# Routing stage of a five-stage transformer kernel: centring by matrix, the low part by TensorE, the last gates in the experts' bodies

## The edit

The norm no longer centres its tokens: the matrix I - 1/64 is multiplied into the experts' first weights and the router at the start of the stage, and stands in the residual's matrix (`c_stack`). VectorE takes the variance from the sum and from the sum of the squares, which ScalarE makes from `h` itself; GpSimd adds two operations per group. TensorE turns each group by a matmul with the identity, accumulates minus the rounded high part into the same bank (`deduct`), and ScalarE copies what is left as the low part. ScalarE also keeps an unrounded copy (`full`), which the router scores in one pass instead of two. The last quarter's logits are kept, and its gates are made in the bodies 0 to 3 of the experts; gates are stored in 4 transfers per quarter instead of 16, and each group's are loaded in two instead of one. The gate steps become functions of their own, otherwise as they were. Eight warm-up matmuls stand at the end of the routing stage and 6 at the start of the experts, instead of 16 there.

```diff
-                    (P["stack_raw"][:, :], A["c_stack"]),
+                    (P["stack_raw"][:, :], A["c_stack"]), (P["centre"][:, :], A["c_centre"]),
...
+class Choice:
...
+def choice_top(nc, dve, C, P, k, logits):
+    at = logits.rearrange("p (b e) -> p b e", e=NE)
+    choice_step(dve, C, k, 1, nc.vector.tensor_reduce(C.top[:, :], at, axis=AX_X, op=ALU.max))
+    choice_step(dve, C, k, 2, nc.vector.tensor_tensor(by_expert(C.below), at, over(C.top[:, :], NE), ALU.subtract))
+    choice_first(nc, dve, C, P, k, 3, C.first)
...
+def choice_weights(nc, act, C, k):
+    act.wait_ge(C.step_done, k * STEPS + GAP)
+    nc.scalar.activation(C.warp[:, :], C.gap[:, :], ACT.Tanh, scale=0.5).then_inc(C.gap_warped, 1)
+    act.wait_ge(C.gap_warped, k + 1)
+    for sign, to in ((-0.5, C.weight[0]), (0.5, C.weight[1])):
+        nc.scalar.activation(to[:, :], C.warp[:, :], ACT.Identity, scale=sign, bias=C.half[:, 0:1]).then_inc(C.weighed, 1)
+
...
+def choice_store(queue, C, P, k, quarter, part, which):
+    n = QB // GB // 2
+    for i in range(2):
+        at = quarter * 2 * n + i * n
+        queue.dma_start(P["gates"][which, at:at + n].rearrange("g e b t -> (g e b) t"),
+                        part[k % 2][:, i * T:(i + 1) * T].bitcast(F32)).then_inc(P["gates_stored"][quarter], 16)
...
 def route(nc, sb, pb, sem, A, P):
...
             @block.vector
             def _(dve):
...
+                def moments(t):
+                    q = t % 2
+                    if t >= 2:
+                        dve.wait_ge(normed, t - 1)
+                    nc.vector.tensor_reduce(total[q][:, :], group(t), axis=AX_X, op=ALU.add).then_inc(summed, 1)
+                    dve.wait_ge(summed, t + 1)
+                    nc.vector.scalar_tensor_tensor(out=mean_square[q][:, :], in0=total[q][:, :], scalar=-1.0 / D,
+                                                   in1=total[q][:, :], op0=ALU.mult,
+                                                   op1=ALU.mult).then_inc(mean_squared, 1)
+                    dve.wait_ge(squared, t + 1)
+                    nc.vector.tensor_reduce(power[q][:, :], halves(square[q][:, :], RB), axis=AX_X,
+                                            op=ALU.add).then_inc(power_ready, 1)
+
+                def scale(t):
+                    q = t % 2
+                    dve.wait_ge(rstd_ready, t + 1)
+                    if t >= 2:
+                        dve.wait_ge(turned, t - 1)
+                    nc.vector.scalar_tensor_tensor(out=halves(scaled[q][:, :], RB), in0=group(t), scalar=float(D) ** 0.5,
+                                                   in1=over(rstd[q][:, :], D), op0=ALU.mult,
+                                                   op1=ALU.mult).then_inc(normed, 1)
+
...
                 for t in range(NRG + 1):
                     if t < NRG:
-                        if t >= 2:
-                            dve.wait_ge(L.normed, t - 1)
-                        norm_centre(nc, dve, L, group(t), t, t % 2)
-                    if t + 1 < NRG:
-                        norm_sum(nc, dve, L, group(t + 1), (t + 1) % 2)
-                    if t >= 2:
-                        rest(t - 2)
+                        moments(t)
                     if t >= 10 and t % PER == 2:
...
-                        take_top(t // PER - 1)
+                        k = t // PER - 1
+                        dve.wait_ge(scored, (k + 1) * PER)
+                        choice_top(nc, dve, C, P, k, ps_logit[k][0:T, 0:QB * NE])
...
+                        choice_next(nc, dve, C, P, t // PER - 1)
+                    if t >= 8 and t % PER == 0:
+                        choice_weigh(nc, dve, C, t // PER - 2)
+                    if t == 1:
+                        dve.wait_ge(weights_copied, 2)
+                        nc.vector.tensor_tensor(P["up_low"][:, :], ps_gates[0][:, :], P["up_high"][:, :].bitcast(F32),
+                                                ALU.subtract).then_inc(up_split, 1)
                     if t >= 1:
-                        if t >= 3:
-                            dve.wait_ge(turned, t - 2)
-                        norm_scale(nc, dve, L, halves(xn[(t - 1) % 2][:, :], RB), t - 1, (t - 1) % 2)
-                rest(NRG - 1)
-                take_top(NQ - 1)
-                take_next(NQ - 1)
-                rest_gates(NQ - 2)
-                weigh(NQ - 1)
-                rest_gates(NQ - 1)
+                        scale(t - 1)
+                choice_low(nc, dve, C, NQ - 2, ps_gates[NQ % 2][:, 0:2 * T])
...
             def _(act):
+                def square_group(t):
+                    if t >= 2:
+                        act.wait_ge(power_ready, t - 1)
+                    nc.scalar.activation(square[t % 2][:, :], P["h"][:, t * RB * D:(t + 1) * RB * D],
+                                         ACT.Square).then_inc(squared, 1)
+
                 def copy_turned(t):
+                    q = t % 2
                     act.wait_ge(turned, t + 1)
                     if t >= 2:
+                        act.wait_ge(stored[q], 64 * (t // 2))
+                    nc.scalar.activation(high[q][:, :], ps_turn[q][:, 0:PAIRS * T], ACT.Copy).then_inc(copied, 1)
+                    if t >= 2:
                         act.wait_ge(scored, t - 1)
-                        act.wait_ge(stored[t % 2], 64 * (t // 2))
-                    nc.scalar.activation(high[t % 2][:, :], ps_turn[t % 2][:, 0:PAIRS * T], ACT.Copy).then_inc(copied, 1)
-
...
+                    nc.scalar.activation(full[q][:, :], ps_turn[q][:, 0:PAIRS * T], ACT.Copy).then_inc(full_copied, 1)
+
+                def copy_rest(t):
+                    q = t % 2
+                    act.wait_ge(deducted, t + 1)
+                    nc.scalar.activation(low[q][:, :], ps_turn[q][:, 0:PAIRS * T], ACT.Copy).then_inc(rested, 1)
+
+                square_group(0)
+                square_group(1)
+                nc.scalar.activation(minus[:, :], P["ident"][:, :], ACT.Copy, scale=-1.0).then_inc(weights_copied, 1)
+                act.wait_ge(centred, 1)
+                nc.scalar.activation(P["up_high"][:, :], ps_gates[0][:, :], ACT.Copy).then_inc(weights_copied, 1)
+                nc.scalar.activation(router[:, :], ps_gates[1][:, 0:2 * NE], ACT.Copy).then_inc(weights_copied, 1)
+                act.wait_ge(C.half_set, 1)
+                for t in range(NRG):
+                    if t >= 6 and t % PER == 2:
+                        choice_weights(nc, act, C, t // PER - 1)
+                    if t + 2 < NRG:
+                        square_group(t + 2)
+                    copy_turned(t)
+                    if t >= 1:
+                        copy_rest(t - 1)
+                    if t >= 8 and t % PER == 0:
+                        k = t // PER - 2
+                        choice_high(nc, act, C, k, ps_gates[k % 2][:, 0:2 * T])
+                copy_rest(NRG - 1)
...
+                act.wait_ge(scored, NRG)
+                nc.scalar.activation(P["last_logits"][:, :], ps_logit[NQ - 1][0:T, 0:QB * NE], ACT.Copy)
...
+                nc.gpsimd.memset(C.half[:, :], 0.5).then_inc(C.half_set, 1)
                 for t in range(NRG):
-                    norm_rstd(nc, pool, L, P["norm_consts"], t, t % 2)
+                    q = t % 2
+                    pool.wait_ge(mean_squared, t + 1)
+                    nc.gpsimd.tensor_tensor(mean_square[q][:, :], mean_square[q][:, :], P["norm_consts"][1][:, 0:RB],
+                                            ALU.add).then_inc(variance_ready, 1)
+                    pool.wait_ge(power_ready, t + 1)
+                    pool.wait_ge(variance_ready, 2 * t + 1)
+                    nc.gpsimd.tensor_tensor(variance[q][:, :], power[q][:, :], mean_square[q][:, :],
+                                            ALU.add).then_inc(variance_ready, 1)
+                    pool.wait_ge(variance_ready, 2 * t + 2)
+                    nc.gpsimd.tensor_tensor(rstd[q][:, :], variance[q][:, :], P["norm_consts"][0][:, 0:RB],
+                                            ALU.pow).then_inc(rstd_ready, 1)
...
-                    if t >= 7 and t % PER == 3:
-                        store_gates((t - 7) // PER)
-                store_gates(NQ - 1)
+                    if t >= 11 and t % PER == 3:
+                        k = t // PER - 2
+                        sp.wait_ge(C.copied, k + 1)
+                        choice_store(sp, C, P, k, k, C.high, 0)
+                        sp.wait_ge(C.rested, k + 1)
+                        choice_store(sp, C, P, k, k, C.low, 1)
+                sp.wait_ge(C.copied, NQ - 1)
+                choice_store(sp, C, P, NQ - 2, NQ - 2, C.high, 0)
+                sp.wait_ge(C.rested, NQ - 1)
+                choice_store(sp, C, P, NQ - 2, NQ - 2, C.low, 1)
...
                 for s in stored:
                     sp.wait_ge(s, 64 * NRG // 2)
...
             @block.tensor
             def _(pe):
                 def turn(t):
...
-                        last = nc.tensor.transpose(ps_turn[t % 2][:, m * T:(m + 1) * T],
```

(179 more changed lines are left out.)

95 lines of the change are left out of this document (17 added, 78 removed).

## What the kernel has to compute

```python
h = h + _L0_ffn_ref(_layernorm(h, axis=-1), router_w, w1, b1, w2, b2)

def _moe(tokens, router_w, w1, b1, w2, b2):
    logits = tokens.astype(jnp.float32) @ router_w.astype(jnp.float32).T
    probs = jax.nn.softmax(logits, axis=-1)
    rw, re = jax.lax.top_k(probs, TOP_K)                    # TOP_K = 2
    rw = rw / jnp.maximum(rw.sum(-1, keepdims=True), 1e-12)
    combine = jnp.zeros((N, E)).at[jnp.arange(N)[:, None], re].set(rw)
    out = tokens                                            # the normed tokens
    for e in range(E):
        h = jax.nn.gelu(tokens @ w1[e] + b1[e], approximate=False)
        out = out + combine[:, e:e + 1] * (h @ w2[e] + b2[e])
    return out
```

## Where the time went without the edit

| | |
|---|---|
| median of 3 runs | 895.45 us (892.0 to 895.65) |
| profiled execution: time, span | 892.77 us, 891.0 us |
| PE, DVE, ACT, POOL busy | 89%, 67%, 51%, 26% of the span |
| stretch 96 to 104 us: PE, DVE, ACT, POOL busy of 8.00 us | 6.15, 6.98, 2.01, 6.02; granted TensorE clock 0.50 |
| stretch 177 to 186 us: the same of 9.00 us | 0.59, 6.67, 1.09, 0.00; granted TensorE clock 0.50 |
| stretch 198 to 350 us: the same of 152.00 us | 151.48, 123.08, 96.38, 36.07; granted TensorE clock 1.00 |

### Its profile

One profiled execution on the slowest core, in us unless ns is written; L12 is line 12 of the kernel. 1 busy time (PEld: TensorE's weight loads), 2 busy tenths in 40 slices (PEclk: granted clock), 3 DMA queues, 4 the chain that ended last, 5 costly groups with the idle time before them and its releaser, 6 DMA issues. The chain is left out here.

```text
span 891.0 us, 20099 instructions
## 1 busy us (share of the span) xinstructions
PE 795.2 (89%) x5744; PEld 590.0 (66%) x5744; DVE 596.9 (67%) x1469; ACT 456.1 (51%) x1060; POOL 228.2 (26%) x328
## 2 busy tenths in 40 slices
PE   6988656649999997499999999999997999999997
PEld 3668655538888885245444444544546999999996
DVE  1886888537888887155555555555554878888886
ACT  4870222126666664255555655556555555556563
POOL 3441754201222223501111111111111222323232
PEclk9999555569999999599999999999997999999999
DMA  9900333300112112322222122222210111111111
GB/s 183 200 7 1 72 71 81 82 20 19 46 45 50 45 45 59 93 58 72 63 66 67 53 75 58 68 64 54 69 26 14 29 28 35 26 35 26 35 26 36
DMA packets 109808, 49.09 MB, mean 55 GB/s; under 512 B 93607, under 2 KB 108923, under 8 KB 109772
## 3 DMA queue, kind: packets, MB, share of 16 engines
q1 hardware_dynamic: 108788, 48.45, 23.8%
q10 hardware_dynamic: 696, 0.18, 0.1%
q0 software_dynamic: 288, 0.02, 0.0%
HBM read 28.94 MB, written 13.37 MB: 47 GB/s over the span
## 5 line engine op out<-in xcount | busy, mean ns | idle before, releaser
L104 POOL TENSOR_TENSOR ln_variance<-ln_power,norm_consts 96x4 f32<-96x4 f32 (+1 forms) x80 | 25.1, 314 | 405.7 <-DVE ln_power L98 405.6
L1256 ACT ACTIVATE attn<-at_scores 96x768 f32<-96x768 f32 x128 | 96.4, 802 | 38.3 <-PE at_scores L1180 38.3
L1294 DVE COPY xm<-at_xm 128x384 f32<-128x384 f32 x64 | 35.7, 558 | 106.1 <-PE at_xm L1166 106.1
L1180 PE MATMUL at_scores<-xm,x_scored 64*96 64x384 f32 x512 | 99.9, 509 | 3.4 <-issue 2.7
L107 POOL TENSOR_TENSOR ln_rstd<-ln_variance,norm_consts 96x4 f32<-96x4 f32 (+1 forms) x80 | 96.6, 1207 | 6.3
L1187 PE MATMUL at_ax<-attn,x_tokens 96*64 96x384 f32 x512 | 95.3, 493 | 0.0
L1298 DVE COPY attn_x<-at_ax 128x384 f32<-128x384 f32 x128 | 70.7, 555 | 34.6 <-PE at_ax L1187 31.2
L1023 DVE TENSOR_TENSOR gated<-hidden,ex_gate 128x384 f32<-128x384 f32 x128 | 69.2, 551 | 33.5 <-ACT hidden L991 21.8
L1495 PE MATMUL la_y<-down_low,hidden_high 128*128 128x256 f32 (+1 forms) x384 | 82.6, 296 | 0.0
L1495 PE MATMUL la_y<-down_high,hidden_high 128*128 128x256 f32 (+1 forms) x384 | 78.0, 285 | 1.7 <-DVE chosen_output L1636 1.7
L1495 PE MATMUL la_y<-down_high,hidden_low 128*128 128x256 f32 (+1 forms) x384 | 77.4, 283 | 0.0
(11 more groups left out here) (163 smaller groups left out, 1761.3 us busy)
## 6 DMA issues: line engine op xcount, KB each, us to landing
x_projected<-xt_dram SPq DMA_DIRECT2D x64, 96.0 KB, 2.4
x_scored<-xt_dram SPq DMA_DIRECT2D x64, 96.0 KB, 2.4
image<-in_x SPq DMA_DIRECT2D x8, 441.0 KB
xs<-ln_high SPq DMA_DIRECT2D x32, 96.0 KB, 2.3
xs<-ln_low SPq DMA_DIRECT2D x32, 96.0 KB, 2.3
xn_dram<-ln_out SPq DMA_DIRECT2D x32, 96.0 KB, 1.7
xt_dram<-ln_turned SPq DMA_DIRECT2D x64, 48.0 KB, 2.0
x_tokens<-xn_dram SPq DMA_DIRECT2D x32, 96.0 KB, 2.1
```

The lines of the kernel that those rows point to most:

```text
L1180: last = nc.tensor.matmul(ps_s[b % 2][0:T, bank(s)], x[q][side(s), b * T:(b + 1) * T], mv, start=True, stop=True)
L1256: nc.scalar.activation(attn[b][:, :].rearrange("p (s n) -> p s n", s=2), ps_s[b % 2][0:T, :].rearrange("p (s n) -> p s n", s=2)[:, :, 0:CH ...
L1294: nc.vector.tensor_copy(m[q][:, k * GT:(k + 1) * GT], ps_m[:, bank(0)]).then_inc(even_copied, 1)
```

## Measured

Run time went down by 1.7%.

The changed kernel took 879.01 us, the median of 4 runs (878.17 to 879.89), beside 894.35 us for the kernel before (892.0 to 895.65): a ratio of 0.9832, 95% interval 0.9806 to 0.9858, faster by 15.3 us or 1.7%. Its profiled execution has a span of 876.8 us, 14.2 us less than before.

The account below looks back on a forecast made before the run. The prediction took a 4.45 us ring of ScalarE copies, store issue and landing to bound the routing loop; 20 us from an earlier experts' start, plus 2, minus 6, gave 16 us faster: 879.5 us, range 869 to 889.

Parts of the forecast that it names:

- this ring of three copies, a store issue and a landing: Routing loop: three 0.47 us ScalarE copies, 0.62 us issue, 2.3 us landing and small gaps, about 4.45 us per group.
- GpSimd needs some 3.3 us per group: Routing loop: GpSimd's three operations, the power taking 2.02 us, need some 3.3 us, second to the 4.45 us limit.
- 2.5 us more for gate steps and gate stores that don't hide: Routing loop: 2.5 us added to the last copy's time of 160 for choice steps and gate stores left uncovered.
- 8.5 us from the last copy to the experts: End of routing stage: the rest, its store and four to six more transfers of 0.62 us take 8.5 us.
- start 20 us earlier: Experts' start: they begin near 171 instead of 191.31, 20 us earlier.
- Ten warm-up matmuls fewer give 2 us: Warm-up before the experts: ten matmuls fewer uncover the gate loads and give 2 us.
- 4 us back for late gate steps in the experts' first bodies: Experts' first bodies: thirteen or so late choice steps of 0.42 us lengthen VectorE's work, about 4 us lost.
- 2 us for their tanh and a later clock: Experts' first bodies: tanh among the gelus and a later clock lose 2 us more.
- The strongest way to a slower kernel: Routing stores: landings stretch to 4.2 us, copies come every 6.35 us, experts begin no earlier, 903 us; slower 0.03.
- the two smaller terms: Around the experts' start: 2 us gained from fewer warm-up matmuls, 6 us lost to late steps, tanh and clock.
- The predicted sum: Whole kernel: 20 us from the earlier experts, plus 2, minus 6, makes 16 us faster.

## Looking back

### Why the prediction came out right, and which of its steps did not

The prediction was 879.5 us, the time is 879.0. The main cause of the gain: the experts begin 15.2 us earlier, of which 9.8 us lie between ScalarE's last rounded copy of a turned group and the experts, 4.0 in the loop of copies ahead of it and 1.4 before the first copy. The end of the routing stage no longer waits for a long queue of gate stores. The four stores per quarter and the rest of the change need each other. With sixteen stores per quarter put back the changed kernel took 893.3 us, as the kernel before (ratio 0.9999); with four stores per quarter alone the kernel before took 889.8 us, 3.3 us less. In the old kernel most of the stores stood beside other work, VectorE's last gate steps at the end, and cost little; in the changed one the second and third quarter's gates leave behind the last group, and 32 issues there take 15.0 us, 8 take 3.9.

- The copy of a group waits for the store of the low part two groups back, and this ring of three copies, a store issue and a landing is 4.45 us long: right. Copies of plain groups, those without gate steps, stand 4.29 us apart, each released by that store; in the kernel before they stood 3.54 us apart. With a third buffer they stand 3.42 us apart, and the kernel took 871.8 us, 7.2 less. The landing of 2.3 us is over half of the ring. The Trainium skill, page "DMA: Bandwidth & Descriptors", section "Anatomy of one DMA — SWDGE (gpsimd) path", puts about 2.0 us of fixed cost on a transfer issued from GpSimd, most of it the confirmation that the last byte has landed. These stores are issued from SyncE, and the size agrees: at least 2.2 us for the 96 KB stores; the 12 KB gate stores of the kernel before landed in 1.5 us, less than that figure, and there the measurement holds.

- GpSimd needs some 3.3 us per group, so it comes second: not so. Its three operations took 2.2 us per group (1.66, 0.36 and 0.20 on average). With the ring opened by the third buffer, ScalarE's copies and TensorE's turn of 2.0 us came next.

- 2.5 us more for gate steps and gate stores that don't hide, so the last copy comes at about 162.5: this step failed. The last copy came at 166.34. Seven intervals stand 9.4 us above the ring in all (5.74, 4.82, 6.84, 4.82, 5.42, 6.85 and 4.90 us, less 4.29 each): six of them with gate steps, and the one of 5.42 us, before group 12, without: there the stores took 2.7 to 3.4 us to land instead of 2.3. VectorE waited up to 4.5 us for ScalarE's copy of the gates and 2.5 us for a score, with the next group's scaling in line behind. With the scaling put ahead of the gate steps the kernel took 871.7 us, 7.4 less.

- 8.5 us from the last copy to the experts, which start 20 us earlier: 9.7 us were measured, with eight gate-store issues behind the last low part where four to six transfers were counted, and with the late last copy the start moved by 15.2 us, not 20. The old end was also read as gate steps with nothing beside them: 32 gate-store issues lay beside and behind those steps, and with four stores per quarter alone it fell from 19.5 to 16.1 us.

- Ten warm-up matmuls fewer give 2 us: the stretch from the first warm-up to the first expert matmul fell from 5.66 to 2.69 us, 3.0 us.

- 4 us back for late gate steps in the experts' first bodies and 2 us for their tanh and a later clock: the expert's group 5 starts 24.3 us after group 0, for 20.6 before, so 3.7 us came back instead of 6. With the last gates made in the routing stage again this stretch took 22.1 us, with the clock at full speed from its start and 1.25 us of waiting for the gate loads, for 0.33 in the changed kernel; so, as an estimate, the late gates and the later clock cost 2 to 3 of the 3.7 us. No table load stands beside the late tanh. The granted clock was 0.50 of full speed until 181.5 us, 2.7 us after the experts' first matmul, and in that time the matmuls follow each other in 0.32 us instead of 0.17.

- The strongest way to a slower kernel, landings of 4.2 us, did not come: the stores landed in 2.3 us in the median and 3.4 at most. Its time of 903 us is a little low by the prediction's own sum: a ring of 6.35 us puts the experts at about 198 us, 6.6 us later than before, and with the two smaller terms the kernel at about 906.

The predicted sum was 20 + 2 - 6 = 16 us; the trace has 15.2 + 3.0 - 3.7 = 14.5, and the span fell by 14.2. The start was overrated by 4.8 us, and the two smaller terms were too harsh by about 3.3 us together, so the miss of the loop hardly shows in the time. That the time was met within half a microsecond is luck: these errors cancelled. That the last gates were moved, which the prediction counted among the gains at the end of the stage, is worth nothing by itself: with them made in the routing stage again the kernel took 878.5 us; the experts then begin 4.2 us later and make up 3.3 us of it by their sixth group.

What stays open: how much of the shorter loop is due to the single scoring pass and how much to VectorE's lighter work, and what the smaller and divided warm-up is worth, since none of these was run by itself. The 3.0 us of the warm-up are read from the trace alone. The third buffer and the earlier scaling were not run together.

### What to carry to other kernels

What a part is worth depends on what stands beside it: four gate stores for sixteen gained 3.3 us in the old kernel and 14.3 in the changed one. After moving work, ask again which queue still has transfers to issue when all other work of the stage is done, and count them. When the last reader of a double buffer is made later, follow the whole way back to the next writer, landing of the store included; a third buffer takes it off the path. On an engine that works in order, put what another engine waits for ahead of steps that wait themselves.

### What the runs showed of the hardware

Turning a group by a plain f32 matmul with the identity instead of by the transpose took TensorE 8 instructions and 2.0 us at a granted clock of 0.50, where the four transposes took 0.9 us at the same clock. GpSimd's power of 96x8 elements took 1.66 us on average in the changed kernel and 2.02 us before, the same operation on the same shape; nothing here shows why. The two bursts of warm-up matmuls, at the end of the routing stage and at the start of the experts, left TensorE idle for 3.04 us between them. Views of stretches of the changed kernel, and then of the changed kernel with the last quarter's gates made in the routing stage again (us; busy time and number of PE, PEld, DVE, ACT, POOL; then the granted clock, the DMA share and GB/s):

```profile
178.00:181.00 3.00, 3.00 (x10) 2.47 (x9) 0.56 (x1) 0.79 (x2) 0.00 (x0) 0.50 0.14 33
181.00:182.00 1.00, 1.00 (x6) 1.00 (x5) 0.56 (x1) 0.62 (x2) 0.00 (x0) 0.68 0.00 0
```

```profile
180.00:182.00 2.00, 1.70 (x8) 1.47 (x8) 0.00 (x0) 1.28 (x1) 1.49 (x4) 0.84 0.00 0
```

In the first the experts' first matmuls, from 178.76, still run at 0.50, the lower of the two levels (1.2 GHz), and the clock rises at about 181.5 us. In the second, with 0.30 us between the bursts, the clock rises between 180 and 182 us and is 1.00 (2.4 GHz) from 181 us on, before the experts' first matmul at 181.91, which takes 0.34 us instead of 0.52.
